# Reciprocal softmax denominators transposed through DRAM by DMAs instead of by TensorE, in a transformer block of four interleaved sequences

### Which function is being tuned?

```python
sim = jnp.einsum('bhwid,bhwjd->bhwij', bq, bk)
sim = jnp.where(mask, -jnp.finfo(sim.dtype).max, sim)
attn = jax.nn.softmax(sim, axis=-1)
out = jnp.einsum('bhwij,bhwjd->bhwid', attn, bv)
...
x = x + o @ wo
```

### What was edited?

The reciprocals (128 tokens x 8 heads) are written by one DMA into a DRAM scratch of 8 rows of 128 tokens, each of the 1,024 four-byte elements going to a place of its own. When that has landed, two DMAs read the rows back, each row to 64 partitions at once, 128 floats per head pair and partition. SyncE issues all three, in two turns, and waits for the write between them. The GpSimd spread, the four TensorE transposes and the ScalarE copy go. The turn order of every engine and the starting positions are new; of those strings only SyncE's are shown.

```diff
--- before.py
+++ after.py
@@ -48,10 +48,10 @@
 
 
 PE_STEPS = ["xT", "qT", "kT", "tok", "s1a", "s1b", "cum", "gcT", "o1", "shift", "tok2", "s2a", "s2b", "o2", "cproj",
-            *layered(["hT", "v", "qk", "qkT", "sA", "sB", "p0", "p1", "p2", "p3", "rdT", "av", "wo",
+            *layered(["hT", "v", "qk", "qkT", "sA", "sB", "p0", "p1", "p2", "p3", "av", "wo",
                       "xs", "h2T", "w1g", "w1a", "w1g2", "w1a2", "w2"])]
 ACT_STEPS = ["XT", "QT", "QmT", "KT", "K2T", "Ktok", "egate", "lnG", "eL", "GcT", "K2tok",
-             *layered(["hT", "v", "sq", "qT", "kT", "e0", "e1", "e2", "e3", "p0", "p2", "rdT", "h2T", "gelu", "gelu2"])]
+             *layered(["hT", "v", "sq", "qT", "kT", "e0", "e1", "e2", "e3", "p0", "p2", "h2T", "gelu", "gelu2"])]
 DVE_STEPS = ["ln0_stats", "ln0_agg", "ln0_eps", "X", "Qm", "bd1", "K2T_1", "K2T",
              "rdot", "rsum", "gsum", "e1", "sig", "G", "R", "A1a", "A1b",
              "Lmin", "Lclip", "Gc", "rGc", "u", "O1", "dS1", "S1", "En",
@@ -63,7 +63,7 @@
              "lnf_stats", "lnf_agg", "lnf_eps", "lnf", "out"]
 POOL_STEPS = ["XT_halo", "ln0_rstd", "gdot", "XT_keep", "O1_halo", "gcb", "Vu", "acc", "bd2", "O1_keep",
               "lnc_rstd", "lnz_rstd",
-              *layered(["halo", "keep", "rnorm", "rdb", "ln_rstd", "xb2"]), "lnf_rstd"]
+              *layered(["halo", "keep", "rnorm", "ln_rstd", "xb2"]), "lnf_rstd"]
 
 
 STAGES = ([(s, None) for s in ("ln0", "xT", "qT", "kT", "tok", "s1a", "s1b", "cum", "gcT", "o1", "shift", "tok2",
@@ -75,24 +75,23 @@
 PERIOD = {
-    "sp": "BACBCCCDABDABCDDCDADBAABA",
...
+    "sp": "ACDDDDBDBABBACACACCDDDBDBBBDBAAAABCCACACC",
...
 BEGIN = {
-    "sp": {"A": (2, 1), "B": (0, 1), "C": (4, 0), "D": (2, 1)},
...
+    "sp": {"A": (2, 1), "B": (2, 1), "C": (1, 1), "D": (1, 1)},
...
@@ -110,7 +109,7 @@
         return chunk * len(self.steps) + self.at[step]
 
 
-def build(nc, x, table, q1T, k1T, k2T, gw, sw, cT, wqkv, qs, ks, wo, lg, lb, w1, b1, w2, b2, out):
+def build(nc, x, table, q1T, k1T, k2T, gw, sw, cT, wqkv, qs, ks, wo, lg, lb, w1, b1, w2, b2, rden_rows, out):
     with ExitStack() as ctx:
         def sb(name, *shape):
             return ctx.enter_context(nc.sbuf_tensor(name, [P, *shape], F32))
@@ -181,7 +180,7 @@
         gdot = gcb = OT = hn
         values = [t[:, :, 0:3:2, :] for t in VE]
         qrT = [b[:, 0:INNER].rearrange("p (t n) -> p t n", t=AT) for b in qT]
-        rdb = rdT = [b[:, 0:INNER] for b in qT]
+        rdT = [b[:, 0:INNER] for b in qT]
         qkrot = [b[:, 0:1024] for b in big]
         oT = [b[:, 512:1024].rearrange("p (t n) -> p t n", t=AT) for b in big]
 
@@ -205,7 +204,7 @@
 
         pe_done, act_done = done("pe_done", PE_STEPS), done("act_done", ACT_STEPS)
         dve_done, pool_done = done("dve_done", DVE_STEPS), done("pool_done", POOL_STEPS)
-        x_in, x1_in, stored = ([sem(f"{n}{u}") for u in range(UNITS)] for n in ("x_in", "x1_in", "stored"))
+        x_in, x1_in, rden_out, rdT_in, stored = ([sem(f"{n}{u}") for u in range(UNITS)] for n in ("x_in", "x1_in", "rden_out", "rdT_in", "stored"))
         kv_kept, row_kept = ([[sem(f"{n}{l}_{u}") for u in range(UNITS)] for l in range(DEPTH)]
                              for n in ("kv_kept", "row_kept"))
         tab_in, tab_made = sem("tab_in"), [sem(f"tab_made{l}") for l in range(DEPTH)]
@@ -347,6 +346,19 @@
                         if prog.first[u]:
                             load_layers()
                         yield
+                elif s == "rdT":
+
+                    sp.wait_ge(dve_done[u], at(dve_done, u, f"rden_{l}"))
+                    with nc.allow_non_contiguous_dma("a column of tokens becomes a row"):
+                        sp.dma_start(rden_rows[u].rearrange("h q -> q h"), rden[u]).then_inc(rden_out[u], 16)
+                    yield
+                    n = prog.chunk[u] * DEPTH + l
+                    sp.wait_ge(rden_out[u], n * 16 + 16)
+                    for r in range(2):
+                        sp.dma_start(rdT[u][r * AD:(r + 1) * AD, :].rearrange("p (t q) -> p t q", t=AT),
+                                     rden_rows[u].rearrange("(t r) q -> r t q", r=2)[r].partition_broadcast(AD)
+                                     ).then_inc(rdT_in[u], 16)
+                    yield
                 elif s == "av":
 
                     sp.wait_ge(pe_done[u], at(pe_done, u, f"av_{l}"))
@@ -494,14 +506,6 @@
                     pool.wait_ge(dve_done[u], at(dve_done, u, f"ss_clip_{l}"))
                     g.tensor_tensor(rnorm[u][:, :], ssq[u][:, :], mhalf[:, :], ALU.pow).then_inc(*I(u, f"rnorm_{l}"))
                     yield
-                elif s == "rdT":
-
-                    pool.wait_ge(dve_done[u], at(dve_done, u, f"rden_{l}"))
-                    g.tensor_tensor(rdb[u].rearrange("p (h d) -> p h d", h=AH),
-                                    rden[u][:, :, None].to_broadcast([P, AH, AD]),
-                                    ones[:, None, 0:AD].to_broadcast([P, AH, AD]),
-                                    ALU.mult).then_inc(*I(u, f"rdb_{l}"))
-                    yield
                 elif s == "xs":
                     rstd_of(u, f"ln_rstd_{l}")
                     yield
@@ -619,10 +623,6 @@
                              for t in (big[u][:, 512 * i:512 * i + 512], S[:, 0:BANK]))
                     A(p, pT, ACT.Copy).then_inc(*I(u, f"p{i}_{l}"))
                     yield
-                elif s == "rdT":
-                    act.wait_ge(pe_done[u], at(pe_done, u, f"rdT_{l}"))
-                    A(rdT[u], S[:, BANK:1024], ACT.Copy).then_inc(*I(u, f"rdT_{l}"))
-                    yield
                 elif s == "h2T":
                     act.wait_ge(pe_done[u], at(pe_done, u, f"h2T_{l}"))
                     act.wait_ge(pool_done[u], at(pool_done, u, f"keep_{l}"))
@@ -852,15 +852,9 @@
                             ins = tr(S[:, c0:c0 + P], big[u][:, p0:p0 + P], ident[:, :])
                     ins.then_inc(*I(u, f"{s}_{l}"))
                     yield
-                elif s == "rdT":
-                    pe.wait_ge(dve_done[u], at(dve_done, u, f"p3_{l}"))
-                    pe.wait_ge(pool_done[u], at(pool_done, u, f"rdb_{l}"))
-                    for t in range(AT):
-                        ins = tr(S[:, BANK + t * P:BANK + (t + 1) * P], rdb[u][:, t * P:(t + 1) * P], ident[:, :])
-                    ins.then_inc(*I(u, f"rdT_{l}"))
-                    yield
                 elif s == "av":
                     pe.wait_ge(act_done[u], at(act_done, u, f"p2_{l}"))
+                    pe.wait_ge(dve_done[u], at(dve_done, u, f"p3_{l}"))
                     slots, keys = seen(u, l, prog.first[u])
                     for t in range(AT):
                         for n in range(keys.start, keys.stop):
@@ -1153,7 +1147,7 @@
                     v.reciprocal(rden[u][:, :], den[u][:, :]).then_inc(*I(u, f"rden_{l}"))
                     yield
                 elif s == "av":
-                    dve.wait_ge(act_done[u], at(act_done, u, f"rdT_{l}"))
+                    dve.wait_ge(rdT_in[u], (prog.chunk[u] * DEPTH + l) * 32 + 32)
                     dve.wait_ge(pe_done[u], at(pe_done, u, f"av_{l}"))
                     v.tensor_tensor(oT[u].rearrange("p t n -> p (t n)"), S[:, 0:INNER], rdT[u],
                                     ALU.mult).then_inc(*I(u, f"oT_{l}"))
@@ -1250,6 +1244,7 @@
     }
     args = [nc.dram_tensor(n, a.shape, _mybir.dt.from_np(a.dtype), kind="ExternalInput").ap()
             for n, a in data.items()]
+    args.append(nc.dram_tensor("rden_rows", (UNITS, AH, P), F32, kind="Internal").ap())
     args.append(nc.dram_tensor("out", (BATCH * SEQ, D), F32, kind="ExternalOutput").ap())
     build(nc, *args)
     r = _run(nc, [data], core_ids=[0])
```

More of the change, by code:

```diff
@@ L77 @@
 PERIOD = {
-    "sp": "BACBCCCDABDABCDDCDADBAABA",
[L79 to L88, removed]
+    "sp": "ACDDDDBDBABBACACACCDDDBDBBBDBAAAABCCACACC",
+    "pool": "DBDACADCACBCDABDCCDAABBDBCBAAACAADBBCACCCCCDCDBBADBADAADBBCCAACDCCDBDDDBABBDBBDAAABACD",
+    "act": "DBCDAAAABCCDABABBACCCCABACCDCDCBDCBBCAAABCDADDDDDBDBBBBCAACBAACADDACDBBBACDCCCCDBACADBBAAACD"
+          "BCDDDADDCDBABBBCBBACADCADADCBABBDCDCCADCADCADDBCBBDBDABA",
+    "pe": "CDABADCDBACDCACCDBDCDBADABDBCBCBAABAACABDCACBDBACADBCBBCACAACDBCBCDCADCABDDCDDDBBABBDCDCCAAD"
+          "BDABADDBCDACBABABBADBCDBCCDCCABADAACBABACACADCBCDCDBCADDCADDBDCABCDCBDBABCDBDDBADADCBDBCABBB"
+          "ACBADCABADCAADAACDCBACDBBCDA",
+    "dve": "DCDBDCBBABDAADBCBADACBDAACDBACBDDCCCDCABABDBDCAAABCDABCCABCBCCBAABBABCACADDCADDBBBDCBCBCAAAA"
+          "CADDCBDBDCCBDCDDBAACBDCBCDAADBDCCBACCBAACDBBADACAABCDBCCCCCBAADDDCADDBCBBCBBCAAADDAADDCBBDDD"
+          "CAABBDCAADBDBBDBCCCCDBCDABBDAADCCDBDDACBDCAAABBBBBBACDDACCDAADDAAACDDACB",
 }
 BEGIN = {
[5 rows of a table removed]
[5 rows of a table added]
 }
```

### Where does the old version spend its time?

One profiled execution on the slowest core, in us unless ns is written; L12 is line 12 of the kernel. 1 busy time (PEld: TensorE's weight loads), 2 busy tenths in 40 slices (PEclk: granted clock), 3 DMA queues, 4 the chain that ended last, 5 costly groups with the idle time before them and its releaser, 6 DMA issues.

```text
span 2199.0 us, 44222 instructions
## 1 busy us (share of the span) xinstructions
PE 2055.4 (93%) x14704; PEld 1493.3 (68%) x14704; DVE 1612.4 (73%) x4864; ACT 1034.8 (47%) x2546; POOL 643.7 (29%) x898
## 2 busy tenths in 40 slices
PE   5889998999989999899998999989999999999997
PEld 3467765777657776577766777667776677756776
DVE  5776689567885668856698567985679866888653
ACT  2255634555345643456434564255542556435552
POOL 3333233223332223322233313333123322333221
PEclk8899999999999999999999999999999999999998
DMA  6000010001000010000100001000010000100000
GB/s 204 1 20 32 27 33 1 30 23 37 23 11 20 25 36 23 16 15 25 36 23 20 11 25 47 12 20 11 25 50 9 20 20 26 41 6 20 20 33 17
DMA packets 46593, 60.27 MB, mean 27 GB/s; under 512 B 11964, under 2 KB 28944, under 8 KB 46352
## 3 DMA queue, kind: packets, MB, share of 16 engines
q1 hardware_dynamic: 41744, 53.03, 7.1%
q10 hardware_dynamic: 4608, 4.20, 0.6%
HBM read 19.43 MB, written 4.19 MB: 11 GB/s over the span
## 4 chain that ended last, share of the span: by engine, by line
PE 63%; issue 17%; DVE 13%; POOL 3%; ACT 3%; DMA 0%; POOLq 0%; DVEq 0%; ACTq 0%
PE psum L912 9%; PE psum L811 8%; PE psum L920 5%; PE psum L801 5%; PE psum L878 5%; PE psum L869 4%; PE psum L852 4%; PE psum L665 3%; PE psum L834 3%; PE psum L679 2%; PE psum L818 2%; ACT big L526 2%; PE psum L785 2%; PE psum L714 2%; PE psum L687 1%
## 5 line engine op out<-in xcount | busy, mean ns | idle before, releaser
L912 PE MATMUL psum<-hT,w 128*128 128x128 f32 (+1 forms) x3072 | 399.8, 280 | 1.3 <-ACT hT L526 1.1
L912 PEld LDWEIGHTS psum<-hT,w 128*128 128x128 f32 (+1 forms) x3072 | 351.9, 180 | 46.4 <-issue 26.5
L403 POOL TENSOR_TENSOR rstd<-ve,mhalf 128x1 f32<-128x1 f32 x192 | 112.6, 588 | 774.0 <-DVE ve L951 441.4
L526 ACT ACTIVATE big<-big,gr 128x256 f32<-128x256 f32 (+1 forms) x512 | 293.6, 577 | 18.6 <-DVE gr L1139 14.3
L495 POOL TENSOR_TENSOR zz<-zz,mhalf 128x16 f32<-128x16 f32 x64 | 186.2, 2909 | 207.4 <-DVE zz L1093 207.4
L811 PE MATMUL psum<-wqkv,hT 128*128 128x512 f32 x512 | 236.4, 603 | 1.8 <-ACT V L526 1.8
L526 ACT ACTIVATE big<-psum 128x1024 f32<-128x1024 f32 (+2 forms) x192 | 135.1, 713 | 137.0 <-PE psum L811 81.1
L526 ACT ACTIVATE hT<-psum 128x256 f32<-128x256 f32 x128 | 48.7, 381 | 314.3 <-PE psum L792 284.1
L1133 DVE CUSTOM_DVE_ANT_0 big<-psum,band 128x256 f32<-128x256 f32 (+1 forms) x512 | 187.0, 403 | 11.1 <-issue 11.1
L920 PE MATMUL psum<-w,big 128*128 128x256 f32 (+1 forms) x768 | 193.4, 393 | 0.7 <-DVE big L1191 0.7
L526 ACT ACT_TABLE_LOAD x146 | 187.3, 1283 | 13.9 <-PE psum L696 11.3
(11 more groups left out here) (144 smaller groups left out, 3704.9 us busy)
## 6 DMA issues: line engine op xcount, KB each, us to landing
K<-K SPq DMA_DIRECT2D x64, 256.0 KB, 2.3
V<-V SPq DMA_DIRECT2D x64, 256.0 KB, 2.5
K<-x SPq DMA_DIRECT2D x32, 128.0 KB, 2.4
x<-x SPq DMA_DIRECT2D x32, 128.0 KB, 2.2
out<-V ACTq DMA_DIRECT2D x32, 128.0 KB, 1.7
wqkv<-wqkv SPq DMA_DIRECT2D x2, 1536.0 KB
w<-w SPq DMA_DIRECT2D x2, 1364.0 KB
w<-w SPq DMA_DIRECT2D x2, 640.0 KB
```

The lines of the kernel that those rows point to most:

```text
L403: g.tensor_tensor(rstd[u][:, :], ve[u][:, :], mhalf[:, 0:1], ALU.pow).then_inc(*I(u, name))
L526: return nc.scalar.activation(out_, in_, func, **kw)
L912: ins = mm(S[0:m, c + n * P:c + (n + 1) * P], w1_s[l][:, k, o + j * P:o + j * P + m], hT[u][:, k, 1:P + 1], start=k == 0, stop=k == KD - 1)
```

### How fast was the old version?

| | before |
|---|---|
| median of 3 runs | 2199.42 us (2198.47 to 2205.74) |
| profiled execution, own time | 2201.61 us |
| profiled execution, span | 2199.0 us |
| TensorE (PE) busy | 2055.4 us, 93% |
| VectorE (DVE) busy | 1612.4 us, 73% |
| ScalarE (ACT) busy | 1034.8 us, 47% |
| GpSimd (POOL) busy | 643.7 us, 29% |
| chain that ended last | PE 63%, issue 17%, DVE 13%, POOL 3%, ACT 3% |
| DMA | 46593 packets, 60.27 MB |

### What did the forecast say?

The prediction took TensorE to bound the kernel: 2199.4 us less 39.2 us of transposes gives 2160.2 us, and about 6 us given back by the new order and uncovered waits makes 2166 us, range 2135 to 2218.

### Faster or slower?

New time over old: 1.2145, so slower.

| | before | after |
|---|---|---|
| median | 2201.38 us (2198.47 to 2205.74, 4 runs) | 2673.89 us (2668.62 to 2679.86, 4 runs) |
| ratio to before | | 1.2145, 95% interval 1.2111 to 1.218 |
| span of the profiled execution | 2199.0 us | 2672.2 us |
| PE busy | 2055.4 us, 93% | 2132.0 us, 80% |
| DVE busy | 1612.4 us, 73% | 1590.9 us, 60% |

What follows compares the result with a forecast made beforehand.

Steps and rivals of the forecast that it cites:

- TensorE bounds the kernel, and its 39.2 us of transposes come off nearly in full: TensorE, busy 261.34 of 275 us: removing 256 transposes of the reciprocals shortens the kernel by nearly 39.2 us, to 2160.2 us.
- The new turn order gives back a few us: Whole kernel: the new order and the few uncovered waits together lose about 6 us of the gain.
- The path through the DMAs takes 8 to 9 us: Reciprocal to multiplication: write up to 4.6 us, both reads about 2.3, issue and semaphores 1 to 2; 8 to 9 us.
- The turns of the other units cover the 2 us that the path grows by: Between reciprocal and multiplication: other three units' turns can cover a path some 2 us longer than before.
- The way to a slower end: Small writes cost two or three times the estimate, VectorE stalls; 2 us in 64 spreads, about 2288 us; slower: chance 0.20.

### Why was the prediction wrong?

The forecast was a gain of about 33 us. The measured outcome is a loss of 472 us, from 2201.4 to 2673.9 us.

**The main cause.** The write of the 1,024 reciprocals as single four-byte elements packed side by side in DRAM takes 9.7 us in the median until its completion lets SyncE issue the reads. This happens in 64 places (64 "spreads": 4 units, 8 chunks, 2 layers), and VectorE, which takes its turns in a fixed order, stands still in all of them: 472.9 us in 49 of them before the multiplication that needs the reads, 96.8 us in the other 15 for work held up behind the same write. With only the placing of the elements changed, 512 bytes apart, that write took 2.6 us and the kernel 2229.8 us; with each token's eight values written in one piece of 32 bytes, 1.4 us and 2148.6 us. With the write, the reads and their waits left out, the kernel took 2112.3 us, so the whole chain of write, wait and reads costs 562 us.

**TensorE bounds the kernel, and its 39.2 us of transposes come off nearly in full: right, but for a kernel without the chain.** In the old turn order, with the spread by GpSimd, the transposes and the copy taken out and nothing in their place, the kernel took 2164.98 us against 2198.94, 34.0 us less (ratio 0.9815 to 0.9861).

**The new turn order gives back a few us: wrong in sign, and small beside the rest.** Without the chain the new order took 2112.3 and the old one 2165.0 us: it is 52.7 us better. With the chain it is 54 us worse (2673.9 against 2620.0). VectorE is busy with other work for less of the time between reciprocal and multiplication, 3.9 us in the mean where the old order with the chain had 5.2, and waits 53.7 us more for the reads; and only the new order puts a load and a copy that VectorE comes to need behind the waiting SyncE (96.8 us). A good order for a short path is a poor one for a long one.

**The path through the DMAs takes 8 to 9 us: this is the term that failed.** From the end of the reciprocal to the start of the multiplication it was 14.3 us in the median. Its largest part, the write, was put at 4.6 us and took 9.7. The prediction took it from a copy of 256 KB that lands in 2.3 us, read as 512 pieces of 512 bytes, and doubled that for twice the pieces. The row was misread: the copy moves one run of 512 floats a partition, so 128 pieces, and the trace of the kernel before has 16,384 packets of 2,048 bytes for the 128 copies of this kind and none of 512. And the number of pieces is not what this write costs: 512 pieces instead of 1,024 still took 8.4 us, and 1,024 pieces far apart 2.6. The Trainium skill, page "DMA: Bandwidth & Descriptors", section "Rules for kernel authors", says that a non-contiguous last dimension becomes one descriptor per element; the packets agree, 147964 against 46593, where 64 spreads of 1,024 plus 512 pieces make 98,304 of the 101,371 more. The reads were underrated too: the row of the copy was read as 2.3 us for both together, while each of them took 3.4 us to landing and the second is issued 0.7 us behind the first.

**The turns of the other units cover the 2 us that the path grows by: wrong even at the estimated length.** With the elements far apart the path was 8.1 us in the mean, the length that was forecast, and the kernel took 2229.8 us: 117.5 us above the run without a chain and 30 above the kernel before. Without a chain the multiplication began 6.4 us after the reciprocal in the mean, in the same turn order; the 1.75 us that the path is longer, 64 times, are 112 of those 117.5 us. So next to none of the extra was covered. In the change the path is 14.7 us in the mean, 8.4 us longer, and 64 times that is 537 of the 562 us. The prediction argued from one spread of the kernel before, with 6.7 us between reciprocal and multiplication, and did not ask whether VectorE had any work left to put into a longer gap.

**The way to a slower end was named, but priced and weighed too low.** It said: small writes at two or three times the estimate, VectorE stalling, 2 us uncovered on TensorE in each of 64 spreads, 128 us lost. The write was 2.1 times the estimate (9.7 against 4.6), which alone is 5.1 us more, and the price took 2. TensorE stood 358.3 us for the multiplication, 5.6 us a spread, and VectorE 472.9 us for the reads, 7.4 us a spread. A second price was left out: while TensorE stood, its granted clock went from 1.00 to 0.50, and the first matmuls behind the stall ran at that level. The output projection's 512 matmuls took 605 ns each instead of 383, 97 us in all. These waits and slower matmuls overlap and do not add up to the 562 us; what the clock alone costs was not tried.

**Not foreseen: SyncE, waiting for the write, holds up its other DMAs.** It issued every write within 0.04 us of the reciprocal, but what stood behind the reads in its order came late. In 7 spreads VectorE waited 59.6 us for a load of x, and in 8 more 37.2 us for a table that GpSimd made late, as it had stood for a row copy issued behind the reads. None of these waits is there without the chain. VectorE did not wait at the multiplication in those 15 spreads, so for the most part it is the same delay met at another turn; what it costs by itself was not tried.

**A rival that did not bear out.** That a DMA depending on another through DRAM is slow whatever it carries: with 32-byte pieces the same two-step path took 7.0 us, in the median.

### What carries over to other kernels?

Before a spread or transpose is moved to DMAs, price the path to the completion of the last DMA, not the engine time it frees: here 34 us of TensorE were bought with 562 us of latency. Take as the cover only the time that the waiting engine needs anyway between producer and consumer in the new turn order (6.4 us here, 3.9 of them busy), since nearly everything beyond it is lost once per use; a stalled TensorE comes back at the lower clock; and look at what the issuing engine holds back while it waits. For a write of small pieces, take the price from a row with the same piece size and the same placing: runs of 32 bytes and single elements 512 bytes apart were fast here. Neither run is a finished way to do this change, since the first left the values untransposed and the second did not read its scattered elements back, and even at the path of the second the kernel was slower than before.

### What did the runs show of the hardware?

The completion of one 4 KB write to DRAM depends on where its four-byte elements land: 1,024 of them packed in 8 rows of 512 bytes 9.7 us, 512 packed in 4 such rows 8.4 us, 1,024 at places 512 bytes apart 2.6 us, 128 pieces of 32 bytes 1.4 us. The time goes with the elements per row (128 in both slow cases), hardly with the number of rows, as if writes into the same place wait for one another and different places go on side by side; that reading is inferred. Which distance is enough between 4 and 512 bytes was not tried. The DMA engines' busy share alone does not show it: where nothing else was in flight they were as good as silent for 9 us while the completion was out. Other DMAs do show it. Between 1.5 us after the issue of a packed write and the issue of its reads, the 2,048-byte packets of copies within SBUF took 468 ns each in the mean, against 96 ns at other times; with the elements far apart they took 87 ns in that same stretch. So a slow write also slowed what ran beside it.

The Trainium skill, page "DMA: Bandwidth & Descriptors", section "Specifications", says that transfers below 512 bytes are done as read-modify-write. The piece size alone does not explain the time here, as the four-byte pieces far apart were as small and were complete in 2.6 us, and 32-byte pieces side by side in 1.4 us; no run shows that it is the mechanism of the 9.7 us.
